# The attention loop of a cross-attention and expert kernel, written out in place of a loop on the engines

### Which function is being tuned?

```python
def attention(q, k, v, W_proj, b_proj):       # per head, HEAD = 16, WINDOW = 64
    scores = jnp.einsum('bhqd,bhkd->bhqk', qh, kh) / np.sqrt(HEAD)
    scores = jnp.where(dist[None, None] > WINDOW, -jnp.inf, scores)
    y = jnp.einsum('bhqk,bhkd->bhqd', jax.nn.softmax(scores, axis=-1), vh)
    return y.transpose(0, 2, 1, 3).reshape(B, T, D) @ W_proj.T + b_proj

def ffn(x, Wg, W1, W3, W2):
    top_v, top_i = jax.lax.top_k(xf @ Wg, 2)
    top_w = jax.nn.softmax(top_v, axis=-1)
    h1, h3 = jnp.einsum('nd,edf->enf', xf, W1), jnp.einsum('nd,edf->enf', xf, W3)
    y = jnp.einsum('enf,efd->end', jax.nn.silu(h1) * h3, W2)
    # the two chosen experts' rows of y, weighted by top_w, are summed

x = x + attention(layernorm(x), ctx, ctx, W_proj, b_proj)
x = x + ffn(layernorm(x), Wg, W1, W3, W2)
```

### Which lines change?

The loop on the engines becomes a loop of the program that writes the kernel: each engine gets its 64 steps as straight code. Every value that a wait compares with, every address and every condition is then a constant; the branches go, and the work they guarded is emitted or left out. Tasks, their order, tiles and waits stay the same.

```diff
--- before.py
+++ after.py
@@ -243,9 +243,8 @@
 
             if s >= lag:
                 task(i, s - lag)
-            else:
-                with eng.If(i > 0):
-                    task(within(i - 1, 0, NIT - 2), s - lag + SPT)
+            elif i > 0:
+                task(i - 1, s - lag + SPT)
 
         def last_of_tile(s, lag):
             return (s - lag) % 4 == 3
@@ -254,7 +253,7 @@
             return i * 4 + s // 4
 
         def turns(eng, step, depth):
-            with eng.Fori(0, NIT) as i:
+            for i in range(NIT):
                 for s in range(SPT):
                     step(i, s)
             for s in range(SPT, SPT + depth):
@@ -278,15 +277,14 @@
                 return
             u, k = s // 8, s % 8
             if u == 0 and k <= late:
-                with eng.If(i > 0):
+                if i > 0:
                     task(i * 2, 8 + k, 0)
             elif k <= late:
                 task(i * 2 + 1, 8 + k, 1)
             elif u == 0:
                 task(i * 2 + 1, k, 1)
-            else:
-                with eng.If(i < NIT - 1):
-                    task(within(i * 2 + 2, 2, B - 2), k, 0)
+            elif i < NIT - 1:
+                task(i * 2 + 2, k, 0)
 
         def prep0(eng, i, s, task):
 
@@ -359,17 +356,15 @@
                 if i is not None:
                     u, k = s // 8, s % 8
                     if k in (2, 4, 6):
-                        with sp.If(i < NIT - 1):
-                            load_item(within(i * 2 + (u + 2), u + 2, B - 2 + u), k // 2 - 1)
+                        if i < NIT - 1:
+                            load_item(i * 2 + (u + 2), k // 2 - 1)
                     if k == 0:
                         if u == 0:
                             load_item(i * 2 + 1, 3)
                             load_v(i * 2 + 1)
-                        else:
-                            with sp.If(i < NIT - 1):
-                                nxt = within(i * 2 + 2, 2, B - 2)
-                                load_item(nxt, 3)
-                                load_v(nxt)
+                        elif i < NIT - 1:
+                            load_item(i * 2 + 2, 3)
+                            load_v(i * 2 + 2)
                     if s % 4 == 3:
                         t, q = tile_of(i, s), (s // 4) % 2
                         sp.wait_ge(S["x2_done"], times(t - 1))
```

### Where does the old version spend its time?

How to read it: one execution, slowest core, us unless ns; L and a number is a source line. 1 busy time by engine, 2 the same in 40 slices (tenths; PEclk the granted TensorE clock), 3 DMA queues, 4 the chain that set the end, 5 groups by cost and what they waited for, 6 DMA issues and landing times.

```text
span 638.7 us, 17273 instructions
## 1 busy us (share of the span) xinstructions
PE 571.9 (90%) x3994; PEld 463.2 (73%) x3995; DVE 359.2 (56%) x751; ACT 339.0 (53%) x899; POOL 316.6 (50%) x361
## 2 busy tenths in 40 slices
PE   4799999999999618899999999979999979999980
PEld 3577777777776407788888888858888768888860
DVE  5888888888887494534535353454433543334350
ACT  3788888888888102534655643623634623424340
POOL 5458468358433122743867664553763743233322
PEclk9999999999999758999999999979999979999995
DMA  7621222222201061441446262242352111111111
GB/s 216 199 73 55 82 82 66 79 77 74 57 33 41 33 198 31 141 109 25 155 93 218 52 200 49 82 148 33 87 160 33 17 33 25 25 33 27 23 18 23
DMA packets 39092, 51.20 MB, mean 80 GB/s; under 512 B 5568, under 2 KB 33728, under 8 KB 39072
## 3 DMA queue, kind: packets, MB, share of 16 engines
q1 hardware_dynamic: 31584, 40.59, 20.0%
q0 software_dynamic: 7488, 10.39, 9.6%
HBM read 41.32 MB, written 9.64 MB: 80 GB/s over the span
## 4 chain that ended last, share of the span: by engine, by line
PE 80%; issue 8%; DVE 5%; POOL 2%; DMA 1%; ACT 1%; POOLq 1%; DVEq 0%; ACTq 0%
PE ps L1326 33%; PE ps L1340 11%; PE ps L1171 6%; PE ps L1342 5%; PE ps L1384 5%; PE ps L1133 5%; PE ps L1158 3%; PE ps L1188 3%; PE ps L1152 3%; PE ps L1210 2%; PE ps L1303 1%; PE ps L1202 1%; DMA out_dram<-y_out,add_row 1%; DVE row_hot L1029 1%; PE ps L1293 1%
## 5 line engine op out<-in xcount | busy, mean ns | idle before, releaser
L1326 PE MATMUL ps<-wts,xT 128*128 x896 | 219.1, 401 | 4.7 <-issue 2.8
L1326 PEld LDWEIGHTS ps<-wts,xT 128*128 128x128 f32 x896 | 169.3, 192 | 39.6 <-issue 5.6
L1098 DVE TENSOR_TENSOR hidden<-ps,gated 128x512 f32<-128x512 f32 x78 | 53.0, 690 | 112.0 <-PE ps L1326 76.5
L1340 PE MATMUL ps<-wts,hT 128*128 x298 | 109.9, 409 | 4.3 <-DVE hT L1113 4.3
L670 ACT ACTIVATE probs<-ps,neg_max 128x192 f32<-128x192 f32 x256 | 104.5, 432 | 14.2 <-DVE neg_max L825 14.0
L550 POOL TENSOR_TENSOR wts<-raw,wts 128x2048 f32 x14 | 73.2, 5228 | 22.8 <-ACT wts L714 14.8
L1342 PE MATMUL ps<-wts,hT 128*128 x298 | 83.6, 281 | 0.0
L598 POOL DMA_INDIRECT out_dram<-y_out,add_row x39 | 62.0, 1590 | 36.6 <-POOL add_row L595 35.5
L756 ACT ACTIVATE gated<-ps 128x512 f32<-128x512 f32 x78 | 45.9, 597 | 55.7 <-PE ps L1326 54.5
L1340 PEld LDWEIGHTS ps<-wts,hT 128*128 128x128 f32 x298 | 56.2, 188 | 16.9 <-issue 5.2
L825 DVE TENSOR_REDUCE neg_max<-ps 128x4 f32<-128x768 f32 x64 | 60.9, 952 | 8.4 <-PE ps L1158 8.4
(11 more groups left out here) (161 smaller groups left out, 867.6 us busy)
## 6 DMA issues: line engine op xcount, KB each, us to landing
raw<-in_L_ffn_W_dram SPq DMA_DIRECT2D x24, 1024.0 KB, 5.2
v_in<-in_ctx_dram SPq DMA_DIRECT2D x16, 256.0 KB, 3.9
k_in<-in_ctx_dram SPq DMA_DIRECT2D x16, 128.0 KB, 2.1
x_in<-in_x_dram SPq DMA_DIRECT2D x16, 128.0 KB, 2.1
x_res<-in_x_dram SPq DMA_DIRECT2D x16, 128.0 KB, 2.1
out_dram<-x SPq DMA_DIRECT2D x16, 128.0 KB, 1.7
xn_rows_dram<-xn SPq DMA_DIRECT2D x16, 128.0 KB, 1.8
xg<-xn_rows_dram,gather_row POOLq DMA_INDIRECT x39, 2.9
```

What stands on the lines that cost most here:

```text
L1098: dve.tensor_tensor(hidden[:, HALF * a:HALF * a + HALF], ps_h[:, 1, a, :], gated[:, HALF * a:HALF * a + HALF], ALU.mult).then_inc(S["hidde ...
L1326: ins = pe.matmul(ps_h[:, m, a, :], xT[n][:, x_part, c, :], w[:, part, c, HALF * a:HALF * a + HALF], start=first or not whole, stop=last)
L1340: pe.matmul(ps_out[:, :], hT[n][:, 0, c, :], w[:, c, :, :].rearrange("p a n -> p (a n)"), start=(c == cs[0]), stop=False)
```

### What were the times without the change?

| | |
|---|---|
| median of 3 runs | 641.77 us (641.76 to 642.5) |
| profiled execution | 640.44 us, span 638.7 us |
| PE (TensorE matmul) busy | 571.9 us, 90% of the span |
| PEld (TensorE weight load) busy | 463.2 us, 73% |
| DVE / ACT / POOL busy | 359.2 / 339.0 / 316.6 us |
| granted TensorE clock, mean | 0.953 |
| instructions | 17273 |

### What happened to the run time?

Slower: a run takes 3.3% more time than it did.

| | before | written out |
|---|---|---|
| median | 641.76 us (638.25 to 643.1, 6 runs) | 662.12 us (661.82 to 663.44, 6 runs) |
| ratio | | 1.0334 [1.0303, 1.0364] |
| profiled span | 638.7 us | 659.9 us |
| PE / DVE busy | 571.9 / 359.2 us | 581.6 / 376.7 us |
| mean granted TensorE clock | 0.953 | 0.941 |

A forecast was written before the change was run, and what follows sets the result against it. The prediction took TensorE to bound the attention loop and summed 0.3 + 0.6 + 0.6 = 1.5 us off 641.77 us, forecasting 640.3 us with a range of 637.5 to 642.6.

The forecast's parts named there:

- TensorE bounds the attention loop: Attention loop: PE busy all 25.00 us of a third-iteration stretch, so a constant wait saves time only where PE starves.
- Three jumps at 0.1 us: Attention loop's jumps back, such as from step 15 to 16: about 0.1 us each, three cost 0.3 us.
- 0.6 us at the entry: Attention loop's entry, pipeline still empty: 0.6 us of the 0.55 and 0.44 us issue time is branches and register work.
- 0.6 us for waits: Last iteration of the attention loop and waits inside the steps: another 0.6 us expected to go.
- Routing and expert stages: The stages outside the attention loop, over 400 us, were expected to stay as they are.
- The other side: Straight code four times as long: some 12 instruction waits of 0.2 us on PE, 644.2 us; slower by over 0.2%: 0.12.
- Small bubbles inside TensorE's busy time: Between groups, about 0.1 us in each of 64 steps; if register work causes half, 3 us go.

### Why was the prediction wrong?

**The main cause.** The expert stage lost 22.7 us, nearly all of it to the order of two instructions that start close together (under 0.1 us apart in most cases) and exclude each other. At each of seven changes of expert, ScalarE casts the new weights, and VectorE and GpSimd then split off the rest: each subtracts 128x2048 values, with both inputs in SBUF. The first takes its own 2.29 us (VectorE) or 4.6 us (GpSimd); the second is held to the end of the first. If VectorE is second it takes 4.4 us longer, its product `hidden` is late, and TensorE, on the path that sets the end, stands for 3.3 us. Behind that stop TensorE's granted clock was 0.75 on average in the written-out kernel, between its levels of 2.4 and 1.2 GHz, where it was 1.00 in the same work before. At the second change of expert the tile took 17.5 us in place of 13.1 and the stretch behind it 6.9 in place of 5.6, 5.7 us together. VectorE was second in 2 of 7 before and 6 of 7 after; the four swaps cost 5.7, 5.7, 5.9 and 5.0 us, 22.3 in sum. With one wait that lets VectorE go first every time, the written-out kernel took 626.13 us in place of 662.12, and the kernel before 628.76 us in place of 641.5.

The Trainium skill, SBUF — State Buffer, section "Who interferes with whom", describes such an exclusive lock: a VectorE instruction with two SBUF inputs against a GpSimd instruction that reads SBUF, where the later one waits for the whole of the earlier. The trace agrees within 0.15 us: VectorE's 6.72 us stand against 6.87, which is 4.61 us of GpSimd and 2.29 of its own, less the 0.03 us by which it came later.

**What swapped them.** ScalarE's cast, which releases GpSimd's split, started 0.40 us behind ScalarE's copies before and 0.30 us after, while VectorE's own path stayed at 1.67 to 1.68 us. In ScalarE's sequencer records of the kernel before, the instruction behind the table read of the expert's number comes 0.12 us after that read's end (306.945 to 307.067 us), at one place of the code, in all four changes of expert that fall into the loop's third slot (the loop's body holds three tiles). Behind its other table reads, 155 of 159 in the expert stage, and everywhere in the written-out kernel, it comes after 0.03 us. The two changes at which VectorE was late already before the change lie in other slots, where the gap isn't. With 16 idle increments ahead of ScalarE's expert loop, in the kernel before, the gap was gone, and the kernel took 662.88 us. With ScalarE alone kept in its loop, in the written-out kernel, the gap was back and the kernel took 640.36 us. So the place of unchanged code within ScalarE's stream decided 20 us.

Two of the four swaps, the sixth change's and the second's, turned leads of 0.04 and 0.08 us, less than the gap. The other two, at the third and fourth change, turned leads of 0.8 and 1.0 us; the traces show them to follow from the swap at the change before. The late split at the second change moved ScalarE's cast for the third back by 6.0 us, but the last row write that GpSimd does ahead of it by only 2.9. So that write ended 1.1 us behind the cast before and 2.0 us ahead of it after, and GpSimd was late for its splits before and ready after. In all six profiles GpSimd came late at the third change where VectorE had been first at the second, also in written-out code, and was ready where VectorE had been second. So the gap acts on two of the swaps, some 11 us, and the other two follow from them.

What makes the gap was not tried; the Trainium skill, Runtime: NRT & Kernel Launch, section "Instruction fetch mechanics", says that instructions are fetched in blocks of 256 and that crossing into the next is mostly hidden. A crossing is a candidate for the gap, and no run here tells it from another.

**Point by point.**

- *TensorE bounds the attention loop, so constant waits bring little there.* Right. It is as full after as before (busy 24.80 us of 25 in a stretch of the third iteration, against 25.00).
- *Three jumps at 0.1 us, 0.6 us at the entry, 0.6 us for waits; 1.5 us in all.* Right in sum for the stretch. The profiled expert stage began 1.5 us sooner (252.21 against 253.68 us). Over three profiles of each form of the loop (the one with ScalarE alone in its loop counted as written out) it began on average at 252.4 against 254.7 us, 2.3 us sooner, and the kernel with only ScalarE left in its loop measured 0.9973 [0.9951, 0.9994] of the kernel before, 1.7 us. The passage over the first jump fell from 0.60 to 0.49 us. From step 16 to the last step the loop took 142.0 to 142.1 us in the three profiles with the loop and 141.1 to 141.2 in the three written out: 0.2 us for each full iteration and 0.5 to 0.6 in the last, 1.0 us where the terms for that part (two jumps and the waits) make 0.8. The 0.6 us at the entry cannot be read from one pair of profiles, and that the profiled 1.5 us equals the sum is partly luck: the start of step 16 lies between 61.8 and 63.8 us in the three profiles with the loop and between 60.8 and 61.6 in those written out, and the granted clock from 17 to 35 us was 1.00 in some of either form and 0.87 to 0.91 in the others.
- *Routing and expert stages, over 400 us, stay as they are.* This step failed. Their instructions stayed, but their places in the code and their relative times moved by 0.1 us, and a near tie there was worth 5 to 6 us each time: the stages took 22.7 us more where the prediction put nothing. A row of the page before pointed at it: 14 equal subtractions of GpSimd with a mean of 5228 ns, where nine took about 4.6 us and five took 5.8 to 6.7. The VectorE group beside it (seven with a mean of 3548 ns, five of 2.29 us and two of 6.7) was not on the page, but in the trace.
- *The other side: written-out code waits for its instructions, 0.2 us each on TensorE, 644.2 us.* The side was right, the mechanism was not. TensorE in the attention loop shows no such waits (48.65 us for an iteration of 16 steps in place of 48.87), and the written-out kernel took 626.13 us once the order of the two engines was held.
- *Small bubbles inside TensorE's busy time might give another 3 us.* They did not: an iteration of 16 steps took 48.87 us before (61.84 to 110.71) and 48.65 us after (61.55 to 110.20), 0.2 us for each in place of the 0.8 us that this needs.

One more difference is not of the change: in the second tile of the expert stage TensorE's granted clock dipped in four of the six profiles, two of either form of the loop, and cost some 1.6 us each time. It was absent in the profile of the kernel before (1.00 from 256 to 264 us) and present in that of the written-out one (0.72, then 0.85), so it is part of the 22.7 us; against it, the two changes that were late in both kernels cost 1.6 us less in the written-out one. What sets the dip is open.

### What carries over to other kernels?

Before calling a stage untouched, look in it for equal instructions with two durations: here a mean of 3.5 us made of 2.29 and 6.7 was a near tie between two engines, and 16 increments ahead of it were enough to tip it. Where VectorE and GpSimd both work from SBUF and one of them feeds the critical engine, fix their order with a semaphore; here one wait was worth 2.2% in the kernel before and 5.4% in the changed one. Compare two forms of a loop only after such ties are fixed: with the order held the difference was 2.6 us in the medians, where without it it was 20 us the other way.

### What did the hardware show that was not expected?

- A gap of 0.09 us in one engine's sequencer, at one fixed place of a loop's code, was gone with 16 instructions put ahead of the loop, and the kernel's time changed by 3.2%.
- Of two instructions of 2.29 and 4.6 us on VectorE and GpSimd, a lead of 0.03 to 0.08 us was enough to hold the later one for the whole of the earlier: it took 6.72 us as VectorE's and 6.68 us as GpSimd's.
- A stop of 3.3 us on TensorE was followed by a stretch at a lower granted clock (0.75 over the next 6.9 us), which took 1.3 us more than the same work at 1.00. With no VectorE split late, the clock was 1.00 from 300 to 600 us in both forms of the kernel.
- A loop whose body is 16 long steps is nearly free where TensorE bounds it: a full iteration took 48.75 to 48.88 us with the jump, the register work and the branches, and 48.64 to 48.74 written out.
